# Routing and scattering of three batches inside the attention loop, with fixed expert regions

**Trace summary.** How to read it: one execution, slowest core, us unless ns; L and a number is a source line. 1 busy time by engine, 2 the same in 40 slices (tenths; PEclk the granted TensorE clock), 3 DMA queues, 4 the chain that set the end, 5 groups by cost and what they waited for, 6 DMA issues and landing times.

```text
span 873.3 us, 10196 instructions
## 1 busy us (share of the span) xinstructions
PE 798.6 (91%) x3588; PEld 440.0 (50%) x3588; DVE 493.7 (57%) x698; ACT 385.2 (44%) x753; POOL 428.6 (49%) x218
## 2 busy tenths in 40 slices
PE   5999897999999999999999999999799998649992
PEld 3688443444445444444544444454344366527771
DVE  4247764766765677676567767646775244202223
ACT  2334434555452556545255554525354544114441
POOL 5100039657548474664767557555566810433331
PEclk9999998999999999999999999999899999969996
DMA  9420370000000000000000000000000060143315
GB/s 297 117 98 1 139 295 0 1 1 1 1 20 1 1 1 1 1 0 20 1 30 1 1 1 1 1 1 1 0 1 1 0 265 1 52 137 104 104 50 174
DMA packets 14626, 41.95 MB, mean 48 GB/s; under 512 B 2384, under 2 KB 8912, under 8 KB 14256
## 3 DMA queue, kind: packets, MB, share of 16 engines
q1 hardware_dynamic: 12320, 35.12, 11.9%
q0 software_dynamic: 2256, 6.18, 1.9%
HBM read 34.00 MB, written 11.32 MB: 52 GB/s over the span
## 4 chain that ended last, share of the span: by engine, by line
PE 82%; DVE 5%; ACT 4%; POOL 3%; issue 3%; DMA 2%; SPq 0%; ACTq 0%; POOLq 0%; DVEq 0%
PE ps L433 21%; PE ps L418 14%; PE ps L421 10%; PE ps L463 8%; PE ps L783 4%; PE ps L449 3%; PE ps L601 3%; PE ps L804 3%; ACT big L850 2%; DVE mxp L1182 2%; PE ps L509 2%; POOL sorted_x L1118 2%; PE ps L477 2%; PE ps L680 1%; POOL big L1070 1%
## 5 line engine op out<-in xcount | busy, mean ns | idle before, releaser
L850 ACT ACTIVATE big<-ps 128x512 f32<-128x512 f32 (+1 forms) x416 | 225.5, 593 | 260.0 <-PE ps L421 248.8
L1182 DVE TENSOR_REDUCE mxp<-ps 128x1 f32<-128x804 f32 x256 | 246.1, 991 | 100.4 <-PE ps L465 100.2
L1070 POOL TENSOR_TENSOR big<-big 128x1024 f32<-128x1024 f32 x96 | 252.0, 2625 | 76.3 <-ACT big L850 70.5
L433 PE MATMUL ps<-big,kvn 128*64 128x512 f32 (+1 forms) x832 | 203.0, 606 | 0.0
L418 PE MATMUL ps<-arr 128*128 128x512 f32 (+1 forms) x416 | 187.8, 451 | 12.1 <-ACT big L850 12.1
L421 PE MATMUL ps<-arr 128*128 128x512 f32 (+1 forms) x416 | 166.0, 399 | 0.2 <-DMA arr<-mrow 0.2
L1066 POOL TENSOR_TENSOR big<-big 128x1024 f32<-128x1024 f32 x16 | 38.1, 2384 | 208.3 <-ACT big L850 208.3
L418 PEld LDWEIGHTS ps<-arr 128*128 128x128 f32 (+1 forms) x416 | 77.0, 185 | 88.1 <-ACT big L850 48.0
L463 PE MATMUL ps<-arr 64*128 64x402 f32 x256 | 96.2, 421 | 10.8 <-DVE mxp L1182 9.0
L463 PEld LDWEIGHTS ps<-arr 64*128 64x128 f32 x256 | 42.2, 186 | 116.3 <-issue 78.0
L433 PEld LDWEIGHTS ps<-big,kvn 128*64 128x64 f32 (+1 forms) x832 | 49.8, 136 | 95.4 <-issue 78.9
(11 more groups left out here) (161 smaller groups left out, 809.2 us busy)
## 6 DMA issues: line engine op xcount, KB each, us to landing
wgu_sb<-in_wgu SPq DMA_DIRECT2D x1, 5632.0 KB, 16.7
big<-in_wdn SPq DMA_DIRECT2D x1, 4096.0 KB, 12.7
sorted_x<-in_blank SPq DMA_DIRECT2D x1, 3999.0 KB, 25.0
big<-sorted_x SPq DMA_DIRECT2D x31, 129.0 KB, 2.3
big<-in_wq SPq DMA_DIRECT2D x4, 512.0 KB, 18.2
big<-in_wo SPq DMA_DIRECT2D x4, 512.0 KB, 5.3
big<-placed_y SPq DMA_DIRECT2D x8, 256.0 KB, 4.7
kraw<-in_ctxk SPq DMA_DIRECT2D x4, 416.0 KB, 6.3
```

Source lines behind the costliest of these rows:

```text
L433: last = mm(ps[64 * r:64 * r + 64, 2, :], kvn[0:m, (g // UNITS) % 2, kt, :], probs[0:m, n % 4, r * 512:r * 512 + 512], start=kt == 0, stop ...
L850: acts(probs[0:m, n % 4, half * 512:half * 512 + 512], ps[0:m, half, :], ACT.Exp).then_inc(s_exp, 1)
L1070: nc.gpsimd.tensor_tensor(accP, accP, probs[:, n % 4, :], ALU.add).then_inc(s_addP, 1)
L1182: V.reduce_max(mxp[:, t, half:half + 1], ps[:, 4 + 2 * half:6 + 2 * half, 0:CW], AX.XY).then_inc(s_mrd, 1)
```

**Timings so far.**

| what | before |
|---|---|
| median of 3 runs | 877.04 us (875.11 to 880.16) |
| profiled execution: its own time, its span | 875.13 us, 873.3 us |
| TensorE busy | 798.6 us, 91% of the span |
| VectorE, ScalarE, GpSimd busy | 57%, 44%, 49% |
| granted TensorE clock, mean over the span | 0.968 |
| moved by DMA | 41.95 MB |

**Reference program.**

```python
x = x + attn(layernorm(x))
x = x + xattn(layernorm(x), ctx)          # scores, softmax and context per head, projected
h = layernorm(x)                          # 1024 tokens x 256
scores = softmax(h @ gate.T)              # 16 experts
topk_w, topk_idx = top_k(scores, 2)
combine = sum(one_hot(topk_idx) * topk_w, axis=1)
gu = einsum('th,ehj->etj', h, w_gate_up)
y = einsum('eti,eih,te->th', swiglu(gu), w_down, combine)
x = x + y + swiglu(h @ shared_gate_up) @ shared_down
```

**Modification.** The routing of batch `b` is cut into six steps (`ROUTE_AT`) and, for batches 0 to 2, put into the last unit of the following batch; its layer norm stands in the second unit of that batch. Each expert has a region of 1024 rows in `sorted_x`, so a pick's row is known from the picks so far (`seen`) without the final counts. The scatters of batches 0 and 1 stand in units 9 and 13, those of batch 2 at the loop's end. Behind the loop batch 3 alone is routed; a table then gives each of the 31 tiles its expert and its first row, which are loaded into registers four ahead. The initial rows of `sorted_x` (`blank`) grow from 3,968 to 18,304 and are written in 17 transfers in units 1 to 8. The ring of loaded tiles has 12 places in place of 15; home rows are ordered by token, so the end loads them in 4 transfers in place of 8.

```diff
-XR = 15
+XR = 12
+REGION = T
+SORTED = E * REGION + IDLE * P
+        ROUTE_AT = {kt: step for step, kt in enumerate((5, 7, 8, 9, 10, 11))}
+        TURN, LOGITS, FIRST, SECOND, RANK, SLOTS = range(6)
+        SCATTER_AT = {2: 0, 6: 1, 10: 2, KT: 3}
+        def norms(g, kt):
+            return g >= UNITS and g % UNITS == 1 and kt == 7
+        def routes(g, kt, step):
+            return g >= UNITS and g % UNITS == UNITS - 1 and ROUTE_AT.get(kt) == step
+        def scatters(g, kt):
+            return g > 2 * UNITS and g % UNITS == 1 and kt in SCATTER_AT
...
@@ def _(sp):
-                    load("blank", sorted_x, blank)
+                if 1 <= g <= 8:
+                    for e in (2 * g - 2, 2 * g - 1):
+                        load("blank", sorted_x[e * REGION:(e + 1) * REGION, :], blank[e * REGION:(e + 1) * REGION, :])
...
+            sp.wait_ge(s_tab, 1)
+            rows = [sp.value_load(tab[0:1, 1, t:t + 1], min_val=0, max_val=SORTED - P) for t in range(4)]
             sp.wait_ge(s_xsc, 16 * TOPK * TT)
             for t in range(NT):
                 if t >= XR:
                     landed(t - XR)
-                sp.dma_start(xring[:, t % XR, :], sorted_x[t * P:(t + 1) * P, :]).then_inc(ld_xt[t % XR], 16)
+                sp.dma_start(xring[t % XR], sorted_x[bass.ds(rows[t], P), :]).then_inc(ld_xt[t % XR], 16)
+                if t + 4 < NT:
+                    rows.append(sp.value_load(tab[0:1, 1, t + 4:t + 5], min_val=0, max_val=SORTED - P))
...
@@ def _(pe):
+            def row_numbers(b, bank):
+                pe.wait_ge(s_pick, b + 1)
+                o = ps[:, bank, 0:2 * E]
+                mm(o, before_m, rt[b][:, 0, :, :], start=True, stop=False)
+                mm(o[:, 0:E], ones_m, seen[:, :], start=False, stop=False)
+                mm(o[:, E:2 * E], ones_m, seen[:, :], start=False, stop=False)
+                mm(o[:, E:2 * E], ones_m, rt[b][:, 0, 0, :], start=False, stop=True).then_inc(s_rows, 1)
...
+                        if g >= UNITS and g % UNITS == UNITS - 1:
+                            pe.wait_ge(s_slot, g // UNITS)
                         transpose_max(g + 1)
...
+                    if routes(g, kt, TURN):
+                        pe.wait_ge(s_rec, g)
+                        turn_tokens(g // UNITS - 1, 3)
+                    if routes(g, kt, LOGITS):
+                        router(g // UNITS - 1, 3)
+                    if routes(g, kt, RANK):
+                        row_numbers(g // UNITS - 1, 3)
...
+            shared_up(0)
+            shared_up(1)
             add_up(G - 1)
...
+            project_context(B - 1, 3)
+            shared_up(2)
+            shared_up(3)
+            turn_tokens(B - 1, 3)
+            router(B - 1, 3)
...
+            row_numbers(B - 1, 3)
...
+            shared_down(5)
+            count_rows()
...
-            experts = [pe.value_load(tab[0:1, t:t + 1], min_val=0, max_val=E - 1) for t in range(NT)]
+            experts = [pe.value_load(tab[0:1, 0, t:t + 1], min_val=0, max_val=E - 1) for t in range(4)]
...
             for t in range(NT + 2):
                 if t < NT:
                     expert_up(t)
+                if 4 <= t + 4 < NT:
+                    experts.append(pe.value_load(tab[0:1, 0, t + 4:t + 5], min_val=0, max_val=E - 1))
...
@@ def _(pool):
+                    if scatters(g, kt):
+                        scatter(g // UNITS - 2, SCATTER_AT[kt])
                     add_to_pool(g, kt)
...
+            for i in range(4):
+                scatter(B - 2, i)
             norm(G - 1)
+            copy_tokens(B - 1)
+            for i in range(4):
+                scatter(B - 1, i)
...
@@ def _(dve):
-                    if (g, kt) == LN3_AT:
-                        dve.wait_ge(s_x2, B - 1)
-                        layer_norm(4, 0)
+                    if norms(g, kt):
+                        normalise(b)
+                    if routes(g, kt, LOGITS):
+                        shift_logits(b, 3)
+                    if routes(g, kt, FIRST):
+                        pick_first(b)
+                    if routes(g, kt, SECOND):
+                        pick_second(b)
+                    if routes(g, kt, SLOTS):
+                        find_slots(b, 3)
```

More of the change, by code:

```diff
@@ L139, in build @@
[L139 to L146, removed]
+        spare = xn[:, :, :, :].rearrange("p a t n -> p (a t n)")
@@ new lines, in build @@
+        tiles_m, tile_rows = fc[:, E * E:E * E + NT], fc[:, E * E + NT:E * E + 2 * NT]
+        region_m = fc[:, E * E + 2 * NT:FINAL]
+        small = kt2[:, :, :].rearrange("p k n -> p (k n)")[0:1]
+        ntile = small[:, 0:2 * E].rearrange("p (a n) -> p a n", a=2)
+        cum = small[:, 32:32 + E]
+        gap = small[:, 48:48 + E]
+        expert = small[:, 64:64 + NT]
+        first_row = small[:, 96:96 + NT]
+        pairs = kraw[:, :, :].rearrange("p k n -> p (k n)")[0:1, 0:E * E].rearrange("p (e f) -> p e f", e=E)
@@ new lines, in build @@
+        past = small[:, 256:256 + NT * E].rearrange("p (t e) -> p t e", t=NT)
+        shift = kraw[:, :, :].rearrange("p k n -> p (k n)")[0:1, 256:256 + NT * E].rearrange("p (t e) -> p t e", t=NT)
+        xs = [part(2048 * b, 2048 * b + 2 * TOPK * XW).rearrange("p (c t n) -> p c t n", c=TOPK, t=2) for b in range(B)]
+        x3T = [part(2048 * b + 1032, 2048 * b + 1544, a=KD) for b in range(B)]
+        rt = [part(2048 * b + 1544, 2048 * b + 1736).rearrange("p (a t e) -> p a t e", a=6, t=2) for b in range(B)]
@@ L147, in build @@
+        xring = [part(2048 * (i // 4) + XW * (i % 4), 2048 * (i // 4) + XW * (i % 4) + XW) for i in range(XR)]
+        ysum = part(16896, 16896 + ROWS // P * D).rearrange("p (t c n) -> p t c n", c=TOPK, t=TT)
         silu_s = part(8192, 8192 + 2 * SI, a=2)
@@ L354, in _ @@
                     load("wsgu", wsgu_sb, wsgu)
-                    load("blank", sorted_x, blank)
+                    load("late", lc, late_c)
+                if 1 <= g <= 8:
+                    for e in (2 * g - 2, 2 * g - 1):
+                        load("blank", sorted_x[e * REGION:(e + 1) * REGION, :], blank[e * REGION:(e + 1) * REGION, :])
+                if g == 8:
+                    load("blank", sorted_x[E * REGION:SORTED, :], blank[E * REGION:SORTED, :])
                 if g == 9:
@@ L603, in project_context, with turn_tokens, router @@
                 last.then_inc(s_o2, 1)
+            def turn_tokens(b, bank):
+                pe.wait_ge(s_xn, 5 + b)
+                for k in range(KD):
+                    for t in range(2):
+                        last = nc.tensor.transpose(ps[:, bank, (2 * k + t) * P:(2 * k + t + 1) * P],
+                                                   xs[b][:, 0, t, k * P:(k + 1) * P], ident[:, :])
+                last.then_inc(s_l3, 1)
+            def router(b, bank):
+                pe.wait_ge(s_x3, b + 1)
+                if b == 0:
+                    arrived(pe, "gate")
+                for t in range(2):
+                    for k in range(KD):
+                        last = mm(ps[:, bank, t * E:(t + 1) * E], x3T[b][:, k, t * P:(t + 1) * P], gate_sb[:, k * E:(k + 1) * E],
+                                  start=k == 0, stop=k == KD - 1)
+                last.then_inc(s_lg, 1)
+            def row_numbers(b, bank):
[5 more added lines that the diff above has]
+                mm(o[:, E:2 * E], ones_m, rt[b][:, 0, 0, :], start=False, stop=True).then_inc(s_rows, 1)
             for g in range(G):
@@ L641, in _ @@
             context(KT * G - 1)
[L644 to L667, removed]
             def shared_up(t):
@@ L724, in tile_ends, with count_rows @@
[L724 to L728, removed]
-            add_up(G - 1)
[L730 to L734, removed]
+            def count_rows():
+                pe.wait_ge(s_cnt, 1)
+                mm(ps[0:1, 3, 0:E], ones_m[:, 0:1], seen[:, :], start=True, stop=True).then_inc(s_cnt, 1)
@@ L937, in _, with tokens_turned, router_exp @@
                 last.then_inc(s_evac["act"], 1)
+            def tokens_turned(b, bank):
+                act.wait_ge(s_l3, b + 1)
+                acts(x3T[b], ps[:, bank, :].rearrange("p (k n) -> p k n", k=KD), ACT.Copy).then_inc(s_x3, 1)
+            def router_exp(b):
+                act.wait_ge(s_rsub, b + 1)
+                acts(rt[b][:, 1, :, :], rt[b][:, 0, :, :], ACT.Exp).then_inc(s_rexp, 1)
             for g in range(G):
@@ L948, in _ @@
                         query_high(g + 2)
-                    if (g, kt) == LN3_AT:
-                        ln_estimate(4)
+                    if norms(g, kt):
+                        ln_estimate(4 + g // UNITS - 1)
+                    if routes(g, kt, TURN):
+                        tokens_turned(g // UNITS - 1, 3)
+                    if routes(g, kt, LOGITS):
+                        router_exp(g // UNITS - 1)
                     if prepares_keys(g, kt):
                         key_high(g // UNITS + 1, KPREP_AT[g % UNITS, kt])
[L954 to L957, removed]
```

(172 more changed lines are left out.)

169 lines of the change are left out of this document (65 added, 104 removed).

**Estimate beforehand.** The prediction took the scatter path behind the attention loop, with TensorE idle, as what the change shortens: 877 - 16 - 1.3 - 1 + 7.5 + 1.5 = 867.7 us, taken as 864 for shrinking tail waits; range 853 to 875 us.

**Effect.** The kernel now needs 0.63% more time.

The change made the kernel slower: 882.63 us (median of 20 runs) against 877.14 us (20 runs), a ratio of 1.0063 with a 95% interval of 1.0041 to 1.0085. The profiled execution took 883.17 us, its span is 881.3 us (875.13 and 873.3 us before).

The account below looks back on a forecast made before the run.

Parts of the forecast that it names:

- TensorE's idle time ahead of the experts: Behind the attention loop, TensorE stands idle for 19.20 us; 15 to 17 us of that go, 16 in the sum.
- slow matmuls: At the experts' start, the first four matmuls take 2.71 us, a later four 1.44 us; 1.3 us saved.
- loads at the end: At the kernel's end, fewer of them may give 1 us.
- register loads: Between the experts, they may cost 1 to 2 us, 1.5 in the sum.
- stalls in the loop: In the attention loop, new TensorE waits for VectorE cost 6 to 9 us together, 7.5 in the sum.
- less waiting behind the loop: Behind the loop, some of the tail's waits for VectorE shrink too, so 867.7 us was taken down to 864.
- The scatters leave the path: Behind the loop, sixteen GpSimd scatters (15.9 us) become twelve issued in the loop or at its end; 2 to 4 us stay exposed.
- Three rounds of small VectorE operations: In the loop, TensorE waits in order for about 35 operations a round; 1 to 2 us more each.
- Three layer norms of two tiles in place of one of four: In the loop, waits for VectorE's maxima of 2.5 to 3 us each against 5.31 us once; about 3 us more.
- The moved matmuls: TensorE's routing matmuls (3.8 us for the router) mostly move into the loop and cost the same there.
- The larger blank: The larger set of initial rows is written while the queues are nearly empty; no cost in the sum.
- The way to the other side: VectorE late in each routing unit costs the loop 15 us, register loads 12 us: near 884 us; 0.08 for over 0.5% slower.

**Why the prediction was wrong.**

The forecast was 864 us, with a range of 853 to 875 us; the kernel took 882.63 us, 0.63% more than before (0.41 to 0.85%).

The main cause of the outcome: putting the routing and the layer norms into the attention loop made the loop 31.1 us longer, against 15.5 us that the stretch from the loop's end to the experts became shorter. The loop has 16 units of some 35 to 43 us; 23 us of the 31 lie in the three units (7, 11 and 15) with the routing. There TensorE, which is full in the loop, stands still for 3.5 to 3.9 us until VectorE has picked each token's second expert. VectorE is late because it has to add up exponentials (1024 columns) between the first and the second pick, and its addition is held up by those of GpSimd. Behind such a wait TensorE ran at a mean granted clock of 0.59 for 7 us.

The forecast's terms against the measured ones, in us: TensorE's idle time ahead of the experts -16 and -17.7; slow matmuls, loads at the end and register loads together -0.8 and -0.3; stalls in the loop +7.5 and +31.1; less waiting behind the loop -3.7 and +2.2; the first unit of the loop, for which there was no term, 0 and -7.35. The measured ones make +8.0.

Point by point:

- The scatters leave the path, and 15 to 17 us of idle time go with them. Right: TensorE's idle time ahead of the experts fell from 19.20 to 1.52 us, and the first expert matmuls from 2.71 to 1.45 us for four.
- Three rounds of small VectorE operations add 1 to 2 us each. This is the step that failed. The two routing units that can be measured whole grew by 8.2 and 8.1 us (from 35.0 to 43.2 and 43.1), the third by 6.9 us. Of 8.2 us, 3.7 us are the wait for the second pick. Another 2.2 to 2.3 us are the slow clock behind it: with the wait filled by seven matmuls whose results nobody reads, the units took 41.0 and 40.7 us, with the clock at 1.00 and the pick no earlier. The rest, about 2.2 us, is as much as the routing's own matmuls take at full clock (0.4, 0.9 and 0.9 us by their starts in that kernel); that it is these was not tried. The forecast counted VectorE's operations as if they ran alone, and not what stands before them in its queue: two maxima of 1 us and an addition that took 2.5 us because GpSimd was adding. Its count of about 35 operations a round is high, too: unit 7 has 26 of the routing.
- What makes the pick late was tried by leaving sums out. With three of the additions beside the pick cut to 64 columns, and the order left alone, VectorE's addition took 0.21 us in place of 2.53, the waits 1.4 us and less in place of 3.7, and the kernel 870.67 us, 0.65% below the kernel before. An addition that nothing holds up takes 1.22 us, so of the 2.3 us some 1.3 are the hold-up by GpSimd and 1.0 the addition's own work; 1.4 us of the wait stay with the picks themselves. As the cut takes work away, 870.67 us isn't the time that a better order would give; and it is about the 871.19 us of the kernel before with only its blank rows loaded later (below).
- Two other orders did not mend it. With the picks one key tile earlier the wait turned up at a maximum (2.08 us, units of 42.5 us, 880.71 us in all); with the second pick ahead of VectorE's addition, and GpSimd's addition held back until it, the wait turned up where TensorE needs the picks' rows in the sorted list (3.77 us, units of 43.2 and 43.6 us, 879.60 us in all).
- Three layer norms of two tiles in place of one of four: about 3 us more. Too low: the units with a layer norm, 5, 9 and 13, came to 4.0 and 5.5 us more and 1.5 us less, 8.0 us in all. Units 9 and 13 also hold scatters now; how much is theirs was not tried. With the layer norm cut in two, besides the earlier picks, the three took 122.7 us in place of 121.3, so that did not shorten them.
- The moved matmuls cost the same in the loop as behind it, and some of the waits for VectorE behind the loop shrink, for which the forecast took 3.7 us off its sum without a row to size it. The loop got its share, but the stage behind it didn't get shorter. From the last exponential to the last matmul of the shared expert it was 58.3 us before and 60.5 us after. Batch 3's picks stand ahead of the shared expert's third tile on VectorE, TensorE waited 4.81 us for that (at 755.40 us), and the granted clock was 0.56 in the 6.6 us behind it. That this wait cost the difference is read from the trace alone.
- Register loads between the experts 1 to 2 us more, fewer loads at the end 1 us less: the stretch from the first expert tile to the end took 97.0 and 96.7 us, so neither shows.
- The larger blank (the initial rows of `sorted_x`) is written while the queues are nearly empty. True: units 1 to 3, in which it is being written, kept their 36.4, 35.4 and 35.0 us. But the forecast missed a gain: taken out of unit 0, the blank rows no longer stand ahead of the next batch's context. The kernel before with that one load moved took 871.19 us, 0.63% less (0.35 to 0.92%). The change had this gain and was slower all the same, so what it did besides costs about 11 us by the two medians (882.63 less 871.19).
- The way to the other side that the forecast named, 884 us, came near the number. Half of it happened: VectorE was late in each routing unit, for 23 us in place of 15. The other half, 12 us of register loads, did not, and the unforeseen 7.35 us in unit 0 hid part of the loss; that the number fits is luck.

VectorE held up by GpSimd is a rule that the Trainium skill states (SBUF — State Buffer, "Who interferes with whom"): a VectorE instruction with two inputs in SBUF contends with a GpSimd instruction that reads SBUF, and the contention is an exclusive lock. The traces here agree: an addition of 64 columns on VectorE took 1.53 us and ended as GpSimd's addition did (398.64 and 398.56 us), and 0.21 us with no addition beside it, while a reduction, which has one input, took its 0.18 us in the middle of one of GpSimd's additions (at 394.99 us, with the picks one key tile earlier).

**What to carry to other kernels.**

Work moved into a loop whose busiest engine is full must be costed by the queue of the engine that delivers, at the very step where the busy engine will ask for it, with what stands ahead there and what can hold it up; a mean busy share of 59% says nothing on that. Here a wait of TensorE of 3.7 us cost more than half as much again in slow matmuls (2.2 to 2.3 us), so a few unneeded matmuls in a wait that can't be avoided can pay for themselves: in the three routing units they brought the kernel from 882.63 to 877.60 us. When a large rewrite moves a bulk load from one place in a queue to another, try that move alone: here it brought 0.63%, and the whole rewrite with it was 0.63% slower than the kernel before.

**What the runs showed that was not expected.**

TensorE's granted clock can fall with no new wait in the rows. In some executions it was 0.67 to 0.78 from 70 to 100 us, ahead of the loop, and the first scores of the loop began at 109 us in place of 101 us, with the same instructions ahead and no wait of TensorE over 0.8 us from 60 to 100 us; the profiled executions of the kernel with the picks one key tile earlier, of that with the second pick ahead of the addition and of the kernel before with its blank rows loaded later are such. Why it falls is open. This is why units are compared by their lengths here and not by their position. The two levels are 1.2 and 2.4 GHz; a stretch of 0.50 with TensorE at work, from 403 to 406 us in unit 7 with the picks one key tile earlier, is the lower one throughout.
